# A graph network kernel: two subtractions of a three-part split made by VectorE instead of GpSimd

## The edit

The two subtractions leave GpSimd's program. VectorE makes the first after batch 3 and the second after batch 8 of the first half, that is, after `row_tables`, which follows batch 2. ScalarE's rounding between the two moves from after pair 2 to after pair 6 of the first half. The values computed are the same.

```diff
@@ gpsimd
-            pool.wait_ge(t_done, NTB)
-            pool.wait_ge(h1_ready, 1)
-            nc.gpsimd.tensor_tensor(h0, h0, hp[0][:, :, :], ALU.subtract).then_inc(rest_ready, 1)
-            pool.wait_ge(rest_ready, 1)
-            pool.wait_ge(h2_ready, 1)
-            nc.gpsimd.tensor_tensor(hp[2][:, :, :], h0, hp[1][:, :, :], ALU.subtract).then_inc(hp_ready, 1)
@@ scalar
                     pair_out(h, n)
-                    if h == 0 and n == 2:
+                    if h == 0 and n == 6:
                         act.wait_ge(rest_ready, 1)
                         nc.scalar.copy(hp[1][:, :, :], h0).then_inc(h2_ready, 1)
@@ vector
                     if b == RING - 1:
                         row_tables()
                         dve.wait_ge(tables_ready, 1)
+                    if b == 3:
+                        dve.wait_ge(h1_ready, 1)
+                        nc.vector.tensor_tensor(h0, h0, hp[0][:, :, :], ALU.subtract).then_inc(rest_ready, 1)
+                    if b == 8:
+                        dve.wait_ge(rest_ready, 1)
+                        dve.wait_ge(h2_ready, 1)
+                        nc.vector.tensor_tensor(hp[2][:, :, :], h0, hp[1][:, :, :], ALU.subtract).then_inc(hp_ready, 1)
                     adds_due(b)
```

## The computation

```python
h = jnp.maximum(_layernorm(x), 0.0)
for k in range(3):
    z = jnp.concatenate([h[dst], h[src], e, cond_e], axis=-1)
    msg = z @ U_W[k].T + U_b[k]
    agg = jax.ops.segment_sum(msg, dst, num_segments=n_nodes)
    h = gru_cell(agg, h, Wih[k], Whh[k], bih[k], bhh[k])
x = x + h
h = jnp.maximum(_layernorm(x), 0.0)
w = edge_weight_n2 * jnp.exp(-lam * edge_weight)
x = x + jax.ops.segment_sum(h[src] * w[:, None], dst, num_segments=3125)
```

## The kernel as it stood

| | |
|---|---|
| Time, median of 3 runs | 1093.72 us (1092.32 to 1095.4) |
| Profiled execution, time | 1093.11 us |
| Profiled execution, span | 1090.9 us |
| TensorE busy | 908.7 us, 83% |
| VectorE busy | 504.1 us, 46% |
| ScalarE busy | 306.9 us, 28% |
| GpSimd busy | 40.8 us, 4% |
| Chain that ended last, by engine | PE 59%, DVE 27%, issue 6%, ACT 3% |

### Its profile

The page is one execution under the profiler, slowest core; times in us unless marked ns, Lnnn a source line. Parts: engine busy times, 40 slices in busy tenths (PEclk is TensorE's granted clock), DMA queues, the critical chain, the costliest instruction groups (busy, mean ns, idle before and its releaser), DMA issues.

```text
span 1090.9 us, 17531 instructions
## 1 busy us (share of the span) xinstructions
PE 908.7 (83%) x7339; PEld 581.8 (53%) x7340; DVE 504.1 (46%) x951; ACT 306.9 (28%) x598; POOL 40.8 (4%) x46
## 2 busy tenths in 40 slices
PE   0370898888958898988897899998799999599997
PEld 0260868686855768686353455554455554344444
DVE  5779969697765969695045201213301122500001
ACT  2662525252531525252233101112211111400000
POOL 2542000000000000000000000000000000000000
PEclk9965999999988999999699899999799999699999
DMA  6540375766728475764930134332052406346862
GB/s 164 160 113 19 79 309 127 274 181 223 214 59 332 103 308 130 272 177 184 382 118 1 64 148 180 138 127 106 1 212 106 165 1 265 158 192 257 342 266 59
DMA packets 134328, 183.21 MB, mean 168 GB/s; under 512 B 108526, under 2 KB 119247, under 8 KB 122594
## 3 DMA queue, kind: packets, MB, share of 16 engines
q1 hardware_dynamic: 129672, 175.67, 45.8%
q0 software_dynamic: 1008, 3.54, 1.1%
q10 hardware_dynamic: 3562, 2.80, 1.0%
HBM read 117.16 MB, written 64.83 MB: 167 GB/s over the span
## 4 chain that ended last, share of the span: by engine, by line
PE 59%; DVE 27%; issue 6%; ACT 3%; ACTq 2%; DVEq 1%; SPq 1%; DMA 0%
PE psum L1233 19%; PE psum L1316 12%; PE psum L1211 9%; DVE area L843 6%; DVE area L840 4%; DVE area L838 4%; PE psum L1256 3%; PE psum L1257 3%; DVE area L850 2%; DVE sumE L863 2%; PE psum L1246 2%; PE psum L1247 2%; PE psum L1248 2%; PE psum L1260 1%; PE psum L1259 1%
## 5 line engine op out<-in xcount | busy, mean ns | idle before, releaser
L1139 PE MATMUL psum<-area 128*128 128x150 bf16 x1050 | 162.0, 233 | 74.9 <-DVE area L843 61.7
L1233 PE MATMUL psum<-area,hp 128*128 128x450 f16 x1050 | 208.8, 360 | 5.3 <-DVE hp L1049 5.3
L1233 PEld LDWEIGHTS psum<-area,hp 128*128 128x128 bf16 x1050 | 103.8, 99 | 110.7 <-issue 12.5
L1140 PE MATMUL psum<-area 128*128 128x75 bf16 x1050 | 156.9, 200 | 0.0
L1141 PE MATMUL psum<-area 128*128 128x75 bf16 x1050 | 156.4, 197 | 0.0
L1139 PEld LDWEIGHTS psum<-area 128*128 128x128 bf16 x1050 | 102.1, 97 | 88.6 <-ACT area L629 29.5
L1316 PE MATMUL psum<-area,firstAgg 128*128 128x450 f32 x350 | 135.8, 549 | 6.2 <-ACT firstAgg L585 6.2
L843 DVE TENSOR_TENSOR area<-area 128x2280 bf16<-128x2280 bf16 x105 | 140.4, 1337 | 0.0
L627 ACT ACTIVATE area<-psum 128x450 f16<-128x450 f32 x175 | 96.8, 553 | 148.7 <-PE psum L1141 147.9
L1013 DVE SCALAR_TENSOR_TENSOR area<-psum,bgate,area 128x450 f32<-128x450 f32 x21 | 14.4, 685 | 209.1 <-ACT area L660 209.1
L1316 PEld LDWEIGHTS psum<-area,firstAgg 128*128 128x128 f32 x350 | 66.8, 191 | 74.2 <-issue 71.7
(11 more groups left out here) (193 smaller groups left out, 775.7 us busy)
## 6 DMA issues: line engine op xcount, KB each, us to landing
w_dram<-area SPq DMA_DIRECT2D x35, 1125.0 KB, 15.6
area<-c_dram SPq DMA_DIRECT2D x14, 2812.5 KB, 9.6
area<-w_dram SPq DMA_DIRECT2D x7, 5625.0 KB, 16.2
x_all<-in_edge_attr SPq DMA_DIRECT2D x196, 128.0 KB, 3.0
c_dram<-area SPq DMA_DIRECT2D x7, 2812.5 KB, 9.5
rec_dram<-area SPq DMA_DIRECT2D x1, 2240.0 KB, 9.2
out<-x_all SPq DMA_DIRECT2D x6, 256.0 KB
area<-in_dst SPq DMA_DIRECT2D x2, 384.0 KB
```

The source lines that it names most:

```text
L1139: nc.tensor.matmul(ps, lo, K[:, 0:2, :], start=True, stop=False)
L1140: nc.tensor.matmul(ps[:, 1, :], lo, K[:, 2, :], start=False, stop=False)
L1233: last = nc.tensor.matmul(psP[J % 2][:, 0:HALF], hp[q][:, s, :], strmC[n % 3][:, s, :], start=s == 0 and q == 0, stop=s == HI - 1 and q == 2)
```

## Measured

The edit hardly moved the run time (-0.38%).

The changed kernel takes 1088.31 us (median of 10 runs, 1087.12 to 1090.48); the kernel before, measured 10 times by then, takes 1091.99 us. The ratio is 0.9962, with a 95% interval of 0.9947 to 0.9977: faster by 0.2 to 0.5%, about 4 us. The two profiled spans differ by 1090.9 - 1086.0 = 4.9 us.

The account below looks back on a forecast made before the run. The prediction took VectorE to set the pace from about 75 to 141 us. Its terms, -11.65 us given back and 7.0 us added, summed to -4.65 us, for 1089.1 us, range 1086.5 to 1092.0 us.

Parts of the forecast that it names:

- VectorE sets the pace from 75 to 141 us, and what it gains moves the end: First half: chain runs through VectorE alone until L843 at 139.86; the product's start at 144.86 and the end move up 4.65 us.
- Without GpSimd's subtractions 11.4 to 11.9 us come back on VectorE: One-row table instructions: L874 gives back 5.97 us and L883 5.4 to 5.9 us, all on the chain.
- VectorE's own two subtractions add 7.0 us, all of it on the chain: Two added VectorE passes over 128x3200, estimated 3.5 us each; VectorE has no idle time to hide them.
- ScalarE's copy among the batches costs at most tenths: ScalarE's 2.86 us copy (L637) moves into the batches, where ScalarE was busy 5.5 of 10 us; at most some tenths show.
- The rival, that the long instructions were slow for a reason of their own: L874 and L883 not slowed by GpSimd: nothing returns, 7.0 us added, 1100.7 us; slower by over 0.3% had chance 0.04.
- The forecast time: Whole changed kernel: 1089.1 us, range 1086.5 to 1092.0; chance 0.75 of faster by over 0.3%.
- The sum of 4.65 us: Net gain on VectorE's chain in the first half: -11.65 + 7.0 = -4.65 us, expected to carry to the end.
- the two engines keeping each other from SBUF: VectorE's L874 and L883 beside GpSimd's subtractions: read as SBUF contention, taking 6.21 and 6.63 us.

## Afterwards

### Why the prediction was right

**The main cause.** GpSimd's two subtractions of 128x3200 stopped VectorE, which sets the pace in the first half. With the subtractions on GpSimd, a cast of one row of 196 elements took 6.21 us and a scalar operation on one row of 1050 stood on the chain for 6.63 us. With the subtractions left out of every engine these took 0.25 and 0.75 us, and the kernel took 1080.49 us beside 1092.26, ratio 0.9895: that is the 11.8 us which the two cost while GpSimd made them. VectorE makes the same two in 3.48 us each, 6.88 us together on the chain, and that is less than what they cost on GpSimd. Ratio measured for the change: 0.9962 (0.9947 to 0.9977), 1088.31 us.

**VectorE sets the pace from 75 to 141 us, and what it gains moves the end.** Right. In the changed kernel the batch behind the one-row tables starts 11.94 us earlier (0.11 us of it from before the tables), and the product at the end of the first half 4.89 us earlier; the difference is the added 6.88 us and 0.17 us on the way from VectorE to TensorE. From 117.61 to 125.11 us the chain runs through TensorE, but VectorE has no idle time there and loses nothing by it. The span is 4.9 us shorter. How exactly such a shift reaches the end is uncertain by over 1 us: with no subtraction on any engine the product came 12.23 us earlier and the span was 13.7 us shorter.

**Without GpSimd's subtractions 11.4 to 11.9 us come back on VectorE.** Right. From the kernel before to the changed one it is 6.21 - 0.25 = 5.96 us and 6.63 - 0.75 = 5.88 us, 11.84 together.

**VectorE's own two subtractions add 7.0 us, all of it on the chain.** Right: 3.40 + 3.48 = 6.88 us there. The estimate of 3.5 us each, drawn from the same operation at 128 and at 512 columns, was 0.02 us off the recorded 3.48.

**ScalarE's copy among the batches costs at most tenths.** Nothing contradicts it. Moved alone, with both subtractions still on GpSimd, it made the kernel 1091.28 us beside 1092.26 (ratio 0.999, 0.9979 to 1.0001), and the product started 0.79 us earlier, not later, as GpSimd's second subtraction then fell partly on instructions of VectorE that it doesn't stop. What the copy by itself takes in the changed kernel was not measured alone; the 0.17 us above bounds what is left on the chain. TensorE's short wait right before the product was 0.32 us in the changed kernel and 0.29 in the two others that have the copy late, against 0.16 us in the two that have it early; what that wait is for, the traces do not show.

**The rival, that the long instructions were slow for a reason of their own** (and 1100.7 us), was wrong. When only ScalarE's copy was moved, other instructions became the long ones: a cast that had taken 0.24 us took 6.32 us, a comparison in a later batch took 5.29 us in place of 0.55, and the scalar operation fell to 0.75.

**The forecast time**, 1089.1 us, was 4.65 us under the 1093.72 us of the first three runs before. Ten runs put the kernel before at 1091.99 us, so that the gain measured by the medians is 3.7 us, by the ratio 4.1 us and in the profiled spans 4.9 us. The sum of 4.65 us lies among them. That the forecast came within 0.8 us of 1088.31 is in part chance: from 1091.99 the same sum gives 1087.3, 1.0 us too low.

**What the prediction did not see.** It read the stop as the two engines keeping each other from SBUF, whatever VectorE does there. It is narrower. With the second subtraction given back to GpSimd, beside the batches, VectorE's adds of one SBUF and one PSUM operand kept their usual length (0.81 us for three), and the next instruction with both operands in SBUF took 5.23 us in place of 0.55. I had expected a loss of up to 6 us there and it was 4.68. The adds differ from the stopped instructions in shape too (65x32), and no run varied the operand's place alone. GpSimd, in turn, is stopped by VectorE. Its subtraction began at 105.28 us there, while VectorE was in an instruction on two SBUF operands until 106.12; its record is 6.97 us long, against 6.34 and 6.50 in the kernel before. The difference is waiting: counted from the end of the VectorE instruction that was running when it began, each of the five subtractions that GpSimd made in three of the kernels took 6.11 to 6.13 us (here 112.25 - 106.12, and 82.10 - 75.97 for the first in the kernel before).

The Trainium skill, SBUF — State Buffer, section "Who interferes with whom", says that a VectorE instruction with two SBUF inputs contends with a GpSimd instruction that reads SBUF, that copies, casts and tensor_scalar contend in their two-port modes, and that one with at most one SBUF input outside these modes does not. The traces agree: the cast and the scalar operation were stopped (6.21 and 6.63 us), as was the comparison of two SBUF tensors (5.23 us), and the adds from PSUM were not (0.81 us for three). That the first two run in a faster mode is seen from their pace: 0.75 us for 1050 elements, where an operation on two tensors of that size takes 1.24. The same section says that issue order decides who blocks. The traces agree in all five cases: GpSimd's subtraction waited out the VectorE instruction that was already running, and VectorE's next one with its operands in SBUF waited out the subtraction.

### What to carry to other kernels

Work that is moved to an idle GpSimd is not free when VectorE is the engine that sets the pace: here each subtraction stopped VectorE for 4.7 to 6.1 us, more than the 3.4 to 3.5 us that VectorE needs to make it itself. Look in the trace for instructions of VectorE far too long for their size (0.24 us in one place, 6.3 in another) and see whether a GpSimd instruction ends with them; the busy share of GpSimd, 4% here, does not show it. If such work must stay on GpSimd, beside VectorE's adds from PSUM is a better place: with some of them there, the stop was 4.7 us in place of 5.9. Where VectorE is waiting anyway should be better still, but that was not measured.

### What the runs showed of the hardware that was not expected

- A stopped VectorE instruction is shown as busy, not as idle. VectorE's idle time in 76 to 80 us was nil in the kernel before, with one instruction in it; the windows of the two kernels show it (length, then busy us and, in brackets, instructions, of PE, PEld, DVE, ACT and POOL, then the granted clock, the busy share of the DMA engines and GB/s). First the kernel before:

```profile
76.00:80.00 4.00, 3.24 (x63) 3.11 (x64) 4.00 (x1) 2.39 (x6) 4.00 (x1) 1.00 0.00 0
```

  The same window of the changed kernel, where VectorE gets through eight:

```profile
76.00:80.00 4.00, 3.80 (x73) 3.66 (x69) 3.83 (x8) 2.90 (x7) 0.00 (x0) 1.00 0.00 0
```

- VectorE's second subtraction, put ahead of a slot add, had a side effect on TensorE: TensorE waited 2.97 us for that add. The granted clock, at its upper level of 2.4 GHz in the window up to 116.6 us, was 0.50, that is 1.2 GHz, from 117.6 us on, and the slot's 32 matmuls took 3.70 us in place of 1.89. The windows of the changed kernel, in the same columns:

```profile
112.00:116.60 4.60, 2.01 (x36) 1.76 (x36) 4.51 (x3) 2.85 (x7) 0.00 (x0) 1.00 0.50 114
116.60:117.60 1.00, 0.00 (x0) 0.03 (x1) 0.69 (x4) 0.00 (x0) 0.00 (x0) 0.80 0.00 0
117.60:121.30 3.70, 3.69 (x35) 3.70 (x36) 3.70 (x6) 0.00 (x0) 0.00 (x0) 0.50 0.00 0
121.30:124.20 2.90, 2.90 (x39) 2.90 (x37) 2.50 (x7) 0.99 (x2) 0.00 (x0) 0.53 0.27 60
124.20:130.00 5.80, 4.94 (x95) 4.71 (x92) 5.62 (x9) 3.60 (x8) 0.00 (x0) 1.00 0.39 89
```

  It cost nothing that can be seen at the end: VectorE stayed busy for 3.70 of the 3.70 us, and TensorE had caught up when the product began (11.94 - 6.88 = 5.06 us gained at VectorE's last batch, 4.89 at the product).

- One more VectorE instruction that is far too long stands on the chain of both kernels, and the change does not touch it. In the changed kernel a scalar operation of VectorE on 128x128 takes 3.34 us beside a GpSimd memset, where it takes 0.34 elsewhere, and 3.26 us of it are on the chain:

```profile
57.36 3.34 DVE L796 TENSOR_SCALAR area<-area,base 128x128 f32<-128x128 f32 x1
...
57.65 2.71 POOL L540 MEMSET x_all<- 128x3120 f32 x1
...
62.48 0.34 DVE L796 TENSOR_SCALAR area<-area,base 128x128 f32<-128x128 f32 x1
```

  It ends at 60.70 us, its usual 0.34 us after the memset (60.36). It is recorded as beginning 0.29 us before the memset, when GpSimd was still at the instruction ahead of it. No run moved the memset, so that it is the cause, and what moving it would give, is not shown.
